# Gate logits from a broadcast adapter table on VectorE, instead of gate columns in the low-rank TensorE product

### What does this kernel compute?

```python
Bx  = einsum('bni,bri->bnr', x, B[ids])         # 8 inputs of 256 tokens, 1024 wide; 8 adapters of rank 16
h   = einsum('bnr,bor->bno', Bx, A[ids])        # adapter output
gate_logits = h @ gate_w                        # 8 experts
top_vals, top_idx = top_k(gate_logits, 2)       # softmax of the two gives w_e, zero elsewhere
out = x + sum_e w_e * (h @ expert_w[e])         # expert_w: 8 x 1024 x 1024
```

### What does the change do?

The gate columns leave the B product, and the 512 KB load of B by rows goes with `BG_product`, the table `BG` and its copies. `gate_product` is turned round: the gate weights, padded to 32 columns, are stationary in four column strips, and A moves through, 128 columns wide. ScalarE copies the four partial sums, one product with a 0/1 matrix (`gate_fold`, after step 1) adds them, and the 8x128 table is written to DRAM and read back as a copy on every partition (`AG_all`, 4 KB each). `route` gets the logits from it by a multiply and a reduction over 16 ranks, two operations more. VectorE copies rows (`even_adapters_after`) ahead of routing, and `g_transposes` and `copy_GT` of an input run one step later, behind the next input's `Bx_transposes`.

```diff
+            nc.gpsimd.memset(gate_wide[:], 0.0).then_inc(zeroed, 1)
...
+            pool.wait_ge(gate_landed, DMA)
+            nc.gpsimd.tensor_copy(gate_wide[:, :, 0:E], gate_sb[:]).then_inc(gate_widened, 1)
...
-            pool.wait_ge(BG_copied, 1)
...
-                nc.gpsimd.tensor_copy(BG_now[q][:, :, R:RG], BG[:, :, bass.ds(a, 1), :]
-                                      .rearrange("p c a e -> p (c a) e")).then_inc(BG_staged, 1)
...
-            act.wait_ge(BG_done, 1)
-            nc.scalar.copy(BG[:].rearrange("p c a e -> p (c a e)"), ps_X[1][:]).then_inc(BG_copied, 1)
+            act.wait_ge(AG_done, QUADS)
+            nc.scalar.copy(AG_parts[:], ps_X[1][:, 0:P]).then_inc(AG_copied, 1)
+            act.wait_ge(AG_folded, 1)
+            nc.scalar.copy(AG_rows[0:E, :], ps_X[0][0:E, 0:P]).then_inc(AG_rows_copied, 1)
+            act.wait_ge(AG_rows_copied, 1)
+            act.dma_start(AG_dram, AG_rows[0:E, :]).then_inc(AG_stored, DMA)
+            act.wait_ge(AG_stored, DMA)
+            act.dma_start(AG_all[:].rearrange("p e n -> p (e n)"),
+                          AG_dram.rearrange("(o e) n -> o (e n)", o=1).to_broadcast([P, E * P])).then_inc(AG_landed, DMA)
             act.wait_ge(ids_landed, DMA)
...
+                turned = x_after(step - 2)
+                if turned is not None:
+                    copy_GT(turned)
                 if b is not None:
                     exps(b)
...
-                    copy_GT(b)
...
+            nc.vector.tensor_reduce(fold[:], ident[:].rearrange("p (n m) -> p m n", n=QUADS)[:, 0:E, :],
+                                    mybir.AxisListType.X, ALU.add).then_inc(folds, 1)
...
+                if b == 0:
+                    dve.wait_ge(AG_landed, DMA)
                 dve.wait_ge(Bx_done, b + 1)
                 parts = ps_B[q][:, BX_AT:].rearrange("p (j n m) -> p j m n", j=J, n=QUADS)
-                step(nc.vector.tensor_reduce(Bx[q][:], parts[:, :, 0:RG, :], mybir.AxisListType.X, ALU.add))
+                step(nc.vector.tensor_reduce(Bx[q][:], parts[:, :, 0:R, :], mybir.AxisListType.X, ALU.add))
+                steps_done()
+                a = dve.value_load(ids_sb[0:1, b:b + 1], min_val=0, max_val=NA - 1)
+                step(nc.vector.tensor_tensor(AG_Bx[:], AG_all[:, :, bass.ds(a * R, R)].unsqueeze(1)
+                                             .to_broadcast([P, J, E, R]),
+                                             Bx[q][:].unsqueeze(2).to_broadcast([P, J, E, R]), ALU.mult))
+                steps_done()
+                step(nc.vector.tensor_reduce(logits[:], AG_Bx[:], mybir.AxisListType.X, ALU.add))
                 steps_done()
                 step(nc.vector.memset(total[:], 1.0))
                 for j in range(J):
-                    step(nc.vector.max(top[:, j, :], Bx[q][:, j, R:RG]))
+                    step(nc.vector.max(top[:, j, :], logits[:, j, :]))
...
+                even_adapters_after(step - 1)
                 v = final_after(step - 1)
                 if v is not None:
                     add(v)
                 b = x_after(step - 1)
                 if b is not None:
                     route(b)
-                even_adapters_after(step - 1)
...
-                pe.wait_ge(BG_staged, 2 * b + 2)
+                pe.wait_ge(BG_staged, b + 1)
...
-                pe.wait_ge(gate_landed, DMA)
+                pe.wait_ge(gate_widened, 1)
                 for k in range(K):
-                    last = nc.tensor.matmul(ps_X[0][:, 0:E], A_T[0][:, k, :], gate_sb[:, k, :],
-                                            start=(k == 0), stop=(k == K - 1))
-                last.then_inc(AG_done, 1)
-
-            def BG_product():
-                pe.wait_ge(B_landed, DMA)
-                pe.wait_ge(tables, 5)
-                for c in range(C):
-                    last = nc.tensor.matmul(ps_X[1][:, c * NA * E:(c + 1) * NA * E], B_sb[:, c * P:(c + 1) * P],
-                                            AG_own[:].rearrange("p a e -> p (a e)"), start=True, stop=True)
-                last.then_inc(BG_done, 1)
+                    n = k % QUADS
+                    part = nc.tensor.matmul(ps_X[1][n * Q:(n + 1) * Q, 0:P], gate_wide[:, k, :], A_T[0][:, k, :],
+                                            start=(k < QUADS), stop=(k >= K - QUADS), tile_position=(0, n * Q))
+                    if k >= K - QUADS:
+                        part.then_inc(AG_done, 1)
+
+            def gate_fold():
+                pe.wait_ge(folds, 1)
+                pe.wait_ge(AG_copied, 1)
+                nc.tensor.matmul(ps_X[0][0:E, 0:P], fold[:], AG_parts[:], start=True, stop=True).then_inc(AG_folded, 1)
...
                 if b is not None:
                     Bx_transposes(b)
+                turned = x_after(step - 2)
+                if turned is not None:
+                    g_transposes(turned)
                 experts_product(step, 2, K)
                 if step == 0:
                     gate_product()
-                if step == FIRST_X - 1:
-                    BG_product()
-                if b is not None:
-                    g_transposes(b)
```

More of the change, by code:

```diff
@@ L15 @@
 DMA = 16
-ROUTE_OPS = 15
-GAP_OP = 5
+ROUTE_OPS = 17
+GAP_OP = 7
 WARM_UP = 5
@@ L25, with adaln_ffn @@
 A_PARTS = ((0, 2), (2, 4), (4, 8))
-def adaln_ffn(nc, x_dram, ids, A_dram, B_rows, B_cols, gate_dram, W_dram, out_dram):
+def adaln_ffn(nc, x_dram, ids, A_dram, B_cols, gate_dram, W_dram, AG_dram, out_dram):
     _, NB, C, S = x_dram.shape
@@ L38, in adaln_ffn @@
     STEPS = BLOCKS * E
-    RG = R + E
     BANKS = 4
@@ L44, in adaln_ffn @@
     CF = CB // FB
-    assert RG <= Q and C % QUADS == 0 and CF * S == N
+    assert C % QUADS == 0 and CF * S == N
     assert NA * R == P and E * R == P and 2 * R == Q and NB == E and E == LANES8 and J == 2 and BLOCKS == 2
@@ L63, in adaln_ffn @@
         other = sb("other", [P, E])
-        own = sb("own", [P, NA])
-        AG_own = sb("AG_own", [P, NA, E])
+        fold = sb("fold", [P, E])
+        gate_wide = sb("gate_wide", [P, K, Q])
+        AG_parts = sb("AG_parts", [P, P])
+        AG_rows = sb("AG_rows", [P, P])
+        AG_all = sb("AG_all", [P, E, P])
+        AG_Bx = sb("AG_Bx", [P, J, E, R])
+        logits = sb("logits", [P, J, E])
         slot_expert = sb("slot_expert", [P, NB, E])
         A_T = [sb(f"A_T{v}", [P, K, P]) for v in range(2)]
-        B_sb = sb("B_sb", [P, D])
         BT_sb = sb("BT_sb", [P, NA, C, R])
         gate_sb = sb("gate_sb", [P, K, E])
-        BG = sb("BG", [P, C, NA, E])
         BG_now = [sb(f"BG_now{q}", [P, C, Q]) for q in range(2)]
@@ L79, in adaln_ffn @@
         BxT = sb("BxT", [P, S])
-        Bx = [sb(f"Bx{q}", [P, J, RG]) for q in range(2)]
+        Bx = [sb(f"Bx{q}", [P, J, R]) for q in range(2)]
         top = sb("top", [P, J, LANES8])
@@ L98, in adaln_ffn @@
         A_landed = [sem(f"A_landed{n}") for n in range(len(A_PARTS))]
-        B_landed = sem("B_landed")
         BT_landed = sem("BT_landed")
@@ L106, in adaln_ffn @@
         zeroed = sem("zeroed")
-        own_steps = sem("own_steps")
+        gate_widened = sem("gate_widened")
+        folds = sem("folds")
         consts_made = sem("consts_made")
@@ L111, in adaln_ffn @@
         AG_done = sem("AG_done")
-        BG_done = sem("BG_done")
-        BG_copied = sem("BG_copied")
+        AG_copied = sem("AG_copied")
+        AG_folded = sem("AG_folded")
+        AG_rows_copied = sem("AG_rows_copied")
+        AG_stored = sem("AG_stored")
+        AG_landed = sem("AG_landed")
         BG_staged = sem("BG_staged")
@@ L187, in _ @@
                 load_W(1, half)
-            sp.dma_start(B_sb[:], B_rows).then_inc(B_landed, DMA)
             sp.dma_start(BT_sb[:], B_cols).then_inc(BT_landed, DMA)
@@ L221, in _ @@
                 nc.gpsimd.memset(other[:].rearrange("p (i h) -> p i h", h=2)[:, :, half], value).then_inc(consts_made, 1)
[L222 to L228, removed]
+            nc.gpsimd.memset(gate_wide[:], 0.0).then_inc(zeroed, 1)
             for q in range(2):
                 nc.gpsimd.memset(BG_now[q][:], 0.0).then_inc(zeroed, 1)
-            pool.wait_ge(zeroed, 3)
+            pool.wait_ge(zeroed, 4)
+            pool.wait_ge(gate_landed, DMA)
+            nc.gpsimd.tensor_copy(gate_wide[:, :, 0:E], gate_sb[:]).then_inc(gate_widened, 1)
             pool.wait_ge(ids_landed, DMA)
             pool.wait_ge(BT_landed, DMA)
-            pool.wait_ge(BG_copied, 1)
             for b in range(NB):
@@ L360, in _ @@
                                               count_up[:, 0:E].unsqueeze(1).to_broadcast([P, NB, E]), ALU.add))
[L361 to L365, removed]
             def route(b):
@@ L387, in route @@
                 for j in range(J):
-                    step(nc.vector.max_index(top_no[:, j, :], top[:, j, :], Bx[q][:, j, R:RG]))
+                    step(nc.vector.max_index(top_no[:, j, :], top[:, j, :], logits[:, j, :]))
                 steps_done()
@@ L592, in _ @@
                     gate_product()
```

(8 more changed lines are left out.)

### What did one profiled run look like?

The page is one execution under the profiler, slowest core; times in us unless marked ns, Lnnn a source line. Parts: engine busy times, 40 slices in busy tenths (PEclk is TensorE's granted clock), DMA queues, the critical chain, the costliest instruction groups (busy, mean ns, idle before and its releaser), DMA issues.

```text
span 167.3 us, 1815 instructions
## 1 busy us (share of the span) xinstructions
PE 160.1 (96%) x586; PEld 85.8 (51%) x586; DVE 86.4 (52%) x246; ACT 56.9 (34%) x108; POOL 5.6 (3%) x30
## 2 busy tenths in 40 slices
PE   5699999999999999999999999999999999989991
PEld 5245544643444444444444446464646464778880
DVE  0030015042665657575748483984454536599772
ACT  3000000193525251616160716175206473554400
POOL 4000000021010000000010000000000000000000
PEclk9999999999999999999999999999999999999999
DMA  4999999999999999999999996494030303009976
GB/s 106 329 428 415 423 423 421 421 419 425 421 417 429 415 423 419 421 417 427 417 423 421 417 382 270 141 413 198 0 129 0 125 0 125 0 8 406 391 325 251
DMA packets 9801, 52.05 MB, mean 311 GB/s; under 512 B 1344, under 2 KB 1856, under 8 KB 4928
## 3 DMA queue, kind: packets, MB, share of 16 engines
q1 hardware_dynamic: 8352, 47.71, 70.1%
q10 hardware_dynamic: 1440, 4.23, 6.7%
HBM read 43.55 MB, written 8.39 MB: 310 GB/s over the span
## 4 chain that ended last, share of the span: by engine, by line
PE 91%; DVE 3%; DMA 3%; issue 0%; ACT 0%; ACTq 0%; SPq 0%; DVEq 0%
PE ps_P L495 68%; PE ps_X L555 7%; PE ps_B L508 5%; PE ps_P L555 4%; DMA W_sb<-W_dram 3%; PE ps_B L555 2%; DVE M_sb L141 2%; PE ps_B L525 1%; PE ps_B L517 1%; PE ps_X L574 1%; PE ps_X L566 1%; DVE M_sb L136 1%; DVE x_keep L435 0%; ACT M_now L282 0%; ACTq L279 0%
## 5 line engine op out<-in xcount | busy, mean ns | idle before, releaser
L495 PE MATMUL ps_P<-W_sb,A_T 128*128 128x512 f32 x256 | 117.5, 608 | 1.6 <-DMA W_sb<-W_dram 1.6
L495 PEld LDWEIGHTS ps_P<-W_sb,A_T 128*128 128x128 f32 x256 | 48.3, 194 | 57.1 <-issue 56.3
L141 DVE COPY M_sb<-ps_P 16x512 f32<-16x512 f32 x32 | 22.0, 686 | 9.2 <-ACT M_sb L136 8.7
L136 DVE COPY M_sb<-ps_P 32x512 f32<-32x512 f32 x30 | 20.6, 686 | 10.6 <-PE ps_P L495 10.1
L136 ACT COPY M_sb<-ps_P 32x512 f32<-32x512 f32 x34 | 19.6, 577 | 14.8 <-PE ps_P L495 14.4
L141 ACT COPY M_sb<-ps_P 16x512 f32<-16x512 f32 x32 | 18.5, 577 | 4.7 <-DVE M_sb L136 4.3
L435 DVE TENSOR_TENSOR x_keep<-x_keep,ps_X 128x512 f32<-128x512 f32 x16 | 10.9, 687 | 16.4 <-PE ps_X L555 16.4
L555 PE MATMUL ps_X<-GT,M_now 128*128 128x256 f32 x64 | 15.2, 381 | 0.0
L380 DVE TENSOR_REDUCE Bx<-ps_B 128x48 f32<-128x192 f32 x8 | 2.9, 357 | 21.8 <-PE ps_B L517 21.8
L275 ACT COPY GT<-ps_B 128x256 f32<-128x256 f32 x8 | 3.0, 373 | 32.0 <-PE ps_B L525 32.0
L555 PEld LDWEIGHTS ps_X<-GT,M_now 128*128 128x128 f32 x64 | 12.0, 190 | 3.2 <-issue 1.8
(11 more groups left out here) (46 smaller groups left out, 59.0 us busy)
## 6 DMA issues: line engine op xcount, KB each, us to landing
W_sb<-W_dram SPq DMA_DIRECT2D x30, 1024.0 KB, 17.6
x_keep<-x_dram SPq DMA_DIRECT2D x8, 1024.0 KB, 22.3
out_dram<-x_keep ACTq DMA_DIRECT2D x8, 512.0 KB, 2.7
out_dram<-x_keep SPq DMA_DIRECT2D x7, 512.0 KB, 3.1
W_sb<-W_dram SPq DMA_DIRECT2D x3, 512.0 KB, 6.4
W_sb<-W_dram SPq DMA_DIRECT2D x2, 256.0 KB, 4.6
B_sb<-B_rows_dram SPq DMA_DIRECT2D x1, 512.0 KB, 11.7
BT_sb<-B_cols_dram SPq DMA_DIRECT2D x1, 512.0 KB, 12.5
```

What stands on the lines that cost most here:

```text
L136: return copy(M_sb[Q * i:Q * i + Q, blk * NA + 2 * j + odd_adapter, :], ps_P[Q * j:Q * j + Q, n, :])
L141: return copy(M_sb[Q * i:Q * i + R, blk * NA + 2 * j + odd_adapter, :], ps_P[Q * j:Q * j + R, n, :])
L495: ins = nc.tensor.matmul(ps_P[:, n, :], A_T[step % 2][:, kk, :], W_sb[slot][:, k, :], start=(kk == 0), stop=(kk == K - 1))
```

### How fast was the old version?

| | before |
|---|---|
| median of 3 runs | 168.59 us (168.47 to 169.38) |
| the profiled execution's own time | 169.23 us |
| its span | 167.3 us |
| TensorE (PE) busy | 160.1 us, 96% |
| VectorE (DVE) / ScalarE (ACT) busy | 86.4 us, 52% / 56.9 us, 34% |
| granted TensorE clock | 1.0 |
| chain that ended last, by engine | PE 91%, DVE 3%, DMA 3% |
| output stores from the ScalarE queue, median to landing | 2.7 us |
| input (x) loads from the SyncE queue, median to landing | 22.3 us |

### What was predicted before the run?

TensorE, busy 96% of the span, was taken to bound the kernel wherever the change acts. 1.73 + 1.68 - 0.6 - 0.3 = 2.5 us saved gave 166.1 us, range 165.3 to 167.5.

### Did it help?

New time over old: 0.9863, so faster.

| | after |
|---|---|
| median of 4 runs | 166.05 us (165.83 to 166.34); before, beside it, 168.53 us |
| ratio to before | 0.9863, 95% interval 0.9826 to 0.9901 |
| the profiled execution's own time, and its span | 166.24 us, 164.1 us |
| TensorE / VectorE / ScalarE busy | 157.2 / 92.4 / 57.0 us |

The kernel became 2.5 us, 1.4%, faster. The first lines of the page after show where the engines' time went: TensorE lost 2.9 us of busy time, VectorE gained 6.0 us.

The account below looks back on a forecast made before the run.

Parts of the forecast that it names:

- the product for the gate columns: On TensorE between expert steps: the product forming the gate columns for all adapters goes, saving 1.73 us.
- the old gate product: On TensorE: 16 passes of full-width stationary tiles, 1.68 us, are replaced by narrow strips.
- its form in strips: On TensorE: 16 passes of 32-wide strips moving 128 columns, put at 0.6 us from the B product's 1.00 us.
- the fold: On TensorE: one more product of 128 columns, at most 0.38 us, put at 0.3 us.
- ready near 30 us: Copied table: ready around 30 us if its transfers land like the stores; first routing wants it near 41 us.
- strongest counter-case: Broadcast load lands near 50 us, TensorE stalls about 5 us at first G, about 171 us; slower overall given 0.06.
- the forecast of 2.7 us for each transfer: Table's two transfers: each assumed to land like the stores, in 2.7 us.
- the two new operations: On VectorE in routing: a multiply and a reduction per input, estimated at 0.8 us and off the path.
- the old margin to the turn of G: Behind routing before the change: routing ended at 63.06, G was needed only at 65.04, so 2 us of slack.
- the later turn of G: One step more of slack, covering the row copies put ahead; TensorE pays the same two transposes.
- the rest lies off the path: VectorE's added work, row copies, turn of G and table were all expected not to delay TensorE.

### Why was the prediction right, and which step of it was loose?

**The main cause is TensorE time on the chain, as forecast.** The prediction said that TensorE sets the time wherever the change acts and that the gain is the product for the gate columns (1.73 us), plus the old gate product (1.68 us), less its form in strips (put at 0.6) and the fold, which adds the strips' partial sums (put at 0.3): 2.5 us. The chain after has 0.57 and 0.32 us for the last two, and the expert steps that follow the strips and the fold take 0.10 and 0.14 us more than those that followed the old gate product and the removed product, which the prediction left out. So the traces give 2.3 us, and 2.5 us was measured (168.53 to 166.05 us, ratio 0.9863, interval 0.9826 to 0.9901). The mechanism was right; that the measured gain meets the forecast to a tenth is partly luck, since the start of the kernel alone varies by 0.9 us between profiles. Undone one at a time, the two terms come back: with only the removed product put back, unused, the kernel took 168.13 us, 2.1 us more than the 166.05 us of the changed kernel, and with only the gate product in its old form it took 167.36 us, 1.3 us more. By the chains from the gate product on, free of the start, these are 1.78 and 1.01 us; less the fold's 0.32 us and the 0.19 us by which the step behind the fold is longer than one right behind another expert step (7.06 against 6.87), they add up to 2.28 us, just what the changed kernel's chain is shorter by.

**The form in strips.** Sixteen passes of 32-wide stationary tiles with 128 moving columns took 0.57 us; sixteen full-width ones with 8 moving columns took 1.69 us. Few moving columns didn't make the latter cheap: the removed product, also sixteen full-width passes but with 64 moving columns, took 1.73 us. The Trainium skill, "TensorEngine Tiling (Array Packing)", section Performance Considerations, advises just this swap where the moving side is narrow, with 4x column tiling at 32 columns. The traces agree in direction: the time fell by a factor of 3.0, or 1.9 with the fold counted in.

**The loads.** With the 512 KB load of B put back alone, the kernel took 166.16 us. The DMA engines show 90% and more until about 102 us, and still that isn't what the kernel waits for.

**The table.** The copied table of logit weights reaches every partition by a 4 KB store and a 512 KB broadcast load. The prediction had it ready near 30 us, and gave as its strongest counter-case a broadcast load that lands 22.3 us after its issue, like the input loads. The load took 9.0 us and was there at 36.7 us, 3.2 us ahead of the first routing. So the counter-case didn't happen, but the forecast of 2.7 us for each transfer, read from stores that ran late in the kernel beside less traffic, was too small: the store let the load be issued only after 4.6 us. A nearer row stood in the profile before, where a 512 KB load among the same weight loads landed 11.7 us after its issue. The input loads on the other queue landed 25.0 us after issue in the same run. The Trainium skill, "DMA: Bandwidth & Descriptors", section Queues, rings and completion order, says that each DMA engine takes turns between the queues that have work, packet by packet. The 9.0 us agrees: neither alone on the engines nor behind everything queued elsewhere.

**The step that was loose: what the longer routing costs, and what hides it.** The prediction put the two new operations at 0.8 us per input, called the old margin to the turn of G 2 us, and took the later turn of G (its transposes, one step later) as what covers the row copies put ahead. The two operations are 0.85 us, but a 0.77 us idle stretch before them belongs to them too, so routing grew by 1.59 us (2.96 to 4.55). The row copies put ahead need no cover: VectorE has idled 0.57 us when routing's input arrives. And the margin that counted wasn't the one to G. Before, the row copy that followed routing ended 0.48 us ahead of the even expert step that needs its banks; 1.59 - 0.48 = 1.11 us matches the stall of 1.13 to 1.14 us that shows three times when the row copies are put back behind the new routing. That one order costs 4.4 us (170.41 us), which would turn the gain into a loss of 1.9 us against before. The later turn of G alone hardly matters: with G turned at the end of its step as before, and the row copies ahead, the kernel took 166.83 us, and its trace holds 0.06 us of waiting for G: the old 2 us of slack covers the 1.59 us by itself. So the forecast that the rest lies off the path was right because the change copies the rows ahead of routing, and not for the reason the prediction gave.

### What carries over to other kernels?

Where one engine's time is the chain, price a change by what it takes off that engine and what it adds, then look for every consumer of the engine that gets the work, not only of the result that moved. The work queued behind the longer stretch may have a shorter deadline (here 0.48 us) than its own result (2 us), and putting it ahead makes the extra time free. Where a product has few moving columns behind full-width weights, price it with the two sides swapped into narrow stationary tiles side by side, the adding of the partial sums included (here 0.57 + 0.32 us against 1.69). And price a transfer by rows taken under the same traffic.

### What did the runs show of the hardware that was not expected?

- VectorE stood idle for 0.77 us between the reduction and the multiply whose operand is addressed by a register value loaded just before; it was at most 0.8 us for seven inputs and 1.05 us for the first. No run here takes the register load away, so that it is the cause is argued from the program's order and not shown.
- The 4 KB store of the table, issued at 23.09 us, let its dependent load be issued only at 27.70 us, 4.6 us later, while the same queue's 512 KB output stores landed in 2.8 us at a quieter time.
- The stretch up to the end of step 0 varies by 0.9 us between profiles of kernels that are alike there (gate product at 14.53 to 15.44 us), which is more than some of the differences looked for.
- Sixteen full-width passes took about as long with 8 moving columns (1.68 us) as with 64 (1.73 us).
